# Two classes of rows for the contextual position tables of an attention stage

### What does this kernel compute?

```python
def _cope(q, sim, pos_emb):
    G = jax.nn.sigmoid(sim)
    P = jnp.flip(jnp.cumsum(jnp.flip(G, axis=-1), axis=-1), axis=-1)
    P = jnp.minimum(P, T_MAX - 1)                       # T_MAX = 64
    P_floor = jnp.floor(P)
    ...
    E = jnp.einsum('bnc,ct->bnt', q, pos_emb)
    E_ceil = jnp.take_along_axis(E, P_ceil_i, axis=-1)
    E_floor = jnp.take_along_axis(E, P_floor_i, axis=-1)
    w = P - P_floor
    return w * E_ceil + (1.0 - w) * E_floor

sim = jnp.einsum('bid,bjd->bij', q, k) * scale
sim = sim + _cope(q, sim, pos_emb)
attn = jax.nn.softmax(sim, axis=-1)
out = jnp.einsum('bij,bjd->bid', attn, v)
...
return out @ Wout + b_out
```

### Which lines change?

Rows are put in two classes by whether the sum of the tanh of half their first 96 gate scores (`key`) is above zero. Each class has its own first entry for every block (`FROM`), and both share the number of knots of each block (`KNOTS`). Every block and knot has a table column of its own: 340 columns instead of 96. The tables are the product of q with the mixes of the first class plus the product of `qfast` (q, set to zero for rows of that class) with the difference of the mixes. They are made in two portions, X and Y. The first entries are no longer added to the keys: ScalarE spreads them into `f`, and VectorE adds the slope's term to that. The hinges go from 23 (400 blocks in all) to 14 (276 blocks in all). The reciprocals of the softmax are spread by matmuls against the identity, not by a ScalarE copy and transposes; GpSimd has no work left in the stage; several buffers become single and some jobs move to other slots.

```diff
-PER, RISE = 5, 2
-BLOCKS = (TMAX // RISE)
+PER = 5
+BLOCKS = 32
 TAIL = BLOCKS * PER
-KIND = 3 * BLOCKS
-EARLY = P - 1
+EARLY = 96
+WIDE = TAIL + PER
+FROM = ((0, 2, 4, 6, 8, 10, 12, 14, 16, 18, 20, 22, 25, 27, 29, 31, 33, 34, 36, 38, 40, 42, 44, 47, 49, 51, 53, 55, 57, 59, 61, 62),
+        (0, 2, 4, 7, 9, 11, 14, 16, 19, 21, 24, 26, 29, 31, 34, 36, 39, 42, 45, 47, 50, 52, 54, 56, 59, 61, 62, 62, 62, 62, 62, 62))
+KNOTS = (3, 4, 5, 5, 6, 7, 7, 8, 8, 9, 9, 9, 9, 10, 10, 11, 11, 11, 11, 12, 13, 13, 14, 14, 14, 12, 10, 8, 6, 4, 2, 1)
...
+HINGES, ENTRIES = hinge_blocks()
+NX = ENTRIES // 2
...
         # the slots (turns)
             if t == 0:
-                jobs += [("bc", i - 1, 1, "act")] + [("q", i + 2, h, "act") for h in range(2)]
+                jobs += [("bc", i - 1, 1, "act"), ("q", i + 2, 0, "act")]
             elif t == 1:
-                jobs += [("kt", i + 2, 0, "act"), ("V", i + 2, 0, "act")] + [("gate", i + 2, x, "act") for x in range(6)]
+                jobs += [("q", i + 2, 1, "act"), ("kt", i + 2, 0, "act")]
+                jobs += [("Y", i + 1, x, "act") for x in range(6)] + [("gate", i + 2, x, "act") for x in range(4)]
             elif t == 2:
-                jobs += [("P", i + 2, x, "act") for x in (0, 1)] + [("out", i - 1, x, "act") for x in (2, 3)]
+                jobs += [("key", i + 2, h, "act") for h in range(2)]
             elif t == 3:
-                jobs += [("P", i + 2, x, "act") for x in (2, 3, 4, 5)]
+                jobs += [("V", i + 2, h, "act") for h in range(2)] + [("out", i - 1, x, "act") for x in (2, 3)]
             elif t == 4:
-                jobs += [("bc", i, 0, "act"), ("V", i + 2, 1, "act")]
+                jobs += [("bc", i, 0, "act")] + [("gate", i + 2, x, "act") for x in (4, 5)]
             elif t == 5:
-                jobs += [("tab", i + 2, x, "act") for x in range(4)]
+                jobs += [("P", i + 2, x, "act") for x in range(6)]
             elif t == 6:
-                jobs += [("out", i, x, "act") for x in (0, 1)]
+                jobs += [("X", i + 2, x, "act") for x in range(6)]
             else:
-                jobs += [("k", i + 2, h, "act") for h in range(2)]
+                jobs += [("k", i + 2, h, "act") for h in range(2)] + [("out", i, x, "act") for x in (0, 1)]
...
         # TensorE
+            def key(j):
+                ...
+                for e in range(2):
+                    last = nc.tensor.matmul(w[e * DH:(e + 1) * DH, :], upto[0:EARLY, EARLY - 1:EARLY - 1 + DH], early[0:EARLY, e, h * HB:(h + 1) * HB], start=True, stop=True)
...
             def tables(jA, jB):
-                tiles = range(4 * (x // 2), 4 * (x // 2) + 4)
+                tiles = range(3 * m, min(3 * m + 3, T))
                 ws = [take(j) for j in (jA, jB)]
                 for i, t in enumerate(tiles):
-                    for e, j in enumerate((jA, jB)):
-                        at = slice(e * DH, (e + 1) * DH)
-                        last = nc.tensor.matmul(ws[e][:, i * KIND:(i + 1) * KIND], q[pair % 3][at, t * P:(t + 1) * P],
-                                                pmix[at, TAIL:TAIL + KIND], start=True, stop=True)
+                    for c, by in enumerate((q[pair % 3], qfast)):
+                        for e, j in enumerate((jA, jB)):
+                            at = slice(e * DH, (e + 1) * DH)
+                            last = nc.tensor.matmul(ws[e][:, i * NX:(i + 1) * NX], by[at, t * P:(t + 1) * P],
+                                                    pmix[at, c * ENTRIES + first:c * ENTRIES + first + NX], start=(c == 0), stop=(c == 1))
...
             def spread(j):
                 for i in range(HALF_TILES):
-                    last = nc.tensor.transpose(w[:, i * P:(i + 1) * P], rcb[:, i, :], ident[:, :])
+                    for e in range(2):
+                        last = nc.tensor.matmul(w[e * DH:(e + 1) * DH, i * P:(i + 1) * P], rc[:, i, e:e + 1].to_broadcast([P, DH]),
+                                                ident[:, :], start=True, stop=True)
...
         # ScalarE
+            def class_rows(pair):
+                act.wait_ge(s_cls, 2 * (pair + 1))
+                for e in range(2):
+                    nc.scalar.activation(early[EARLY:P, e, :], late[e * DH + 32:(e + 1) * DH, :], ACT.Copy).then_inc(s_aux, 1)
...
             def table(j):
+                if kind == "X":
+                    if x == 0 and pair >= 2:
+                        act.wait_ge(s_S, 2 * T * (pair - 1))
+                    nc.scalar.activation(f[pair % 2][:, :, e * T + t0:e * T + t1, :],
+                                         each[:, 0:BLOCKS, :].rearrange("p a (t o) -> p a t o", o=1).to_broadcast([P, BLOCKS, t1 - t0, PER]),
+                                         ACT.Copy)
+                    each, first = each[:, BLOCKS:NX, :], BLOCKS
+                nc.scalar.activation(tab[:, first - BLOCKS:first - BLOCKS + each.shape[1], e * T + t0:e * T + t1], each, ACT.Copy).then_inc(s_ra, 1)
...
         # GpSimd
-                nc.gpsimd.tensor_tensor(k[pair % 2][:, 0:TAIL], kg[:, :], pmix[:, 0:TAIL], ALU.add).then_inc(s_kt, 1)
...
         # VectorE
             def first_hinge(pair):
+                for x in range(n1, n0):
+                    last = nc.vector.tensor_tensor(over[:, x, :], over[:, x, :], p2[:, BLOCKS, :, PER - 1], ALU.add)
...
+                whole = f[pair % 2][:, :, :, :].rearrange("p a t r -> p (a t r)")
+                chain.link(nc.vector.tensor_tensor(whole, whole, tmp[:, :], ALU.add))
...
+            def classes(pair):
+                dve.wait_ge(s_ra, number("key", pair, 1))
+                nc.vector.scalar_tensor_tensor(qfast[:, :], late[:, :], 0.0, q[pair % 3][:, :], ALU.is_gt, ALU.mult).then_inc(s_cls, 1)
+                dve.wait_ge(s_cls, 2 * pair + 1)
+                nc.vector.tensor_scalar(late[:, :], late[:, :], above[:, :], None, ALU.is_gt).then_inc(s_cls, 1)
```

More of the change, by code:

```diff
@@ L452, in _ @@
                         transposes(j, z, g, h)
-PER, RISE = 5, 2
-BLOCKS = (TMAX // RISE)
+PER = 5
+BLOCKS = 32
 TAIL = BLOCKS * PER
-KIND = 3 * BLOCKS
-EARLY = P - 1
+EARLY = 96
 LATE = TAIL - EARLY
+WIDE = TAIL + PER
+FROM = ((0, 2, 4, 6, 8, 10, 12, 14, 16, 18, 20, 22, 25, 27, 29, 31, 33, 34, 36, 38, 40, 42, 44, 47, 49, 51, 53, 55, 57, 59, 61, 62),
+        (0, 2, 4, 7, 9, 11, 14, 16, 19, 21, 24, 26, 29, 31, 34, 36, 39, 42, 45, 47, 50, 52, 54, 56, 59, 61, 62, 62, 62, 62, 62, 62))
+KNOTS = (3, 4, 5, 5, 6, 7, 7, 8, 8, 9, 9, 9, 9, 10, 10, 11, 11, 11, 11, 12, 13, 13, 14, 14, 14, 12, 10, 8, 6, 4, 2, 1)
 def hinge_blocks():
[L465 to L478, removed]
+    out, at = [], 2 * BLOCKS
+    for l in range(1, max(KNOTS) + 1):
+        has = [a for a in range(BLOCKS) if KNOTS[a] >= l]
+        out.append((l, has[0], has[-1] + 1, at))
+        at += has[-1] + 1 - has[0]
+    return out, at
+HINGES, ENTRIES = hinge_blocks()
+NX = ENTRIES // 2
+COVER = [max(l for l, a0, a1, at in HINGES if a0 <= a < a1) for a in range(BLOCKS)]
+LIMITED = [max(a + 1 for a in range(BLOCKS) if FROM[c][a] + COVER[a] < TMAX - 1) for c in range(2)]
+LAST_X = max(n for n, (l, a0, a1, at) in enumerate(HINGES) if at < NX)
+FIRST_Y = min(n for n, (l, a0, a1, at) in enumerate(HINGES) if at + a1 - a0 > NX)
 def cope_tables():
@@ L501, in bend @@
         entry(j - 1, w, m)
[L503 to L517, removed]
+    classes = np.zeros((2, TMAX, ENTRIES), np.float32)
+    for c in range(2):
+        for a in range(BLOCKS):
+            first = FROM[c][a]
+            entry(first, 1.0, classes[c, :, a])
+            entry(first + 1, 0.5, classes[c, :, BLOCKS + a])
+            entry(first, -0.5, classes[c, :, BLOCKS + a])
+            for l, a0, a1, at in HINGES:
+                if a0 <= a < a1 and first + l < TMAX:
+                    bend(first + l, -float(l), classes[c, :, a])
+                    bend(first + l, 0.5, classes[c, :, at + a - a0])
+    mixes = np.zeros((TMAX, 2 * ENTRIES + 1), np.float32)
+    mixes[:, 0:ENTRIES] = classes[0]
+    mixes[:, ENTRIES:2 * ENTRIES] = classes[1] - classes[0]
+    entry(TMAX - 1, 1.0, mixes[:, 2 * ENTRIES])
     return upto, most, mixes
@@ L526, in hinge_portions @@
 def hinge_portions():
-    first = BLOCKS
-    total = first + sum(a1 - a0 + 3 for l, a0, a1 in HINGES)
+    first = 2 * BLOCKS + 8
+    total = first + sum(a1 - a0 + 3 for l, a0, a1, at in HINGES)
     out, done, m = [[] for _ in range(T)], first, 0
-    for n, (l, a0, a1) in enumerate(HINGES):
-        if done >= total * (m + 1) / T and m < T - 1:
+    for n, (l, a0, a1, at) in enumerate(HINGES):
+        while done >= total * (m + 1) / T and m < T - 1:
             m += 1
@@ L564, in cope_stage @@
         early, late = sb("early", [P, 2, S]), sb("late", [P, S])
-        p2s = [sb(f"p2_{i}", [P, BLOCKS, 2 * T, PER]) for i in range(2)]
+        qfast = sb("qfast", [P, S])
+        p2s = [sb(f"p2_{i}", [P, BLOCKS + 1, 2 * T, PER]) for i in range(2)]
         f = [sb(f"f{i}", [P, BLOCKS, 2 * T, PER]) for i in range(2)]
```

(135 more changed lines are left out.)

94 lines of the change are left out of this document (51 added, 43 removed).

### What does the profiler show before the change?

How to read it: one execution, slowest core, us unless ns; L and a number is a source line. 1 busy time by engine, 2 the same in 40 slices (tenths; PEclk the granted TensorE clock), 3 DMA queues, 4 the chain that set the end, 5 groups by cost and what they waited for, 6 DMA issues and landing times. The chain is left out here.

```text
span 4708.4 us, 53581 instructions
## 1 busy us (share of the span) xinstructions
PE 3906.9 (83%) x20680; PEld 2456.5 (52%) x20680; DVE 3640.0 (77%) x3312; ACT 2493.8 (53%) x4287; POOL 187.6 (4%) x212
## 2 busy tenths in 40 slices
PE   7998459888899898989899889988988975189991
PEld 3433335555555555555555555555555544056661
DVE  3667399999999999999999999999999974100002
ACT  3455236666666666666666666666666653011110
POOL 2000000000000000000000000000000000500005
PEclk9999679898999988899988899998889986599996
DMA  2000200000000000000000000000000000222213
GB/s 57 1 9 9 68 8 5 5 5 5 5 18 5 6 5 5 5 12 11 5 6 5 5 5 17 5 5 6 5 5 5 5 3 1 71 90 71 71 45 116
DMA packets 86666, 94.11 MB, mean 20 GB/s; under 512 B 19936, under 2 KB 75168, under 8 KB 86432
## 3 DMA queue, kind: packets, MB, share of 16 engines
q1 hardware_dynamic: 76576, 61.53, 4.3%
q0 software_dynamic: 9856, 29.37, 1.9%
HBM read 61.52 MB, written 29.36 MB: 19 GB/s over the span
## 5 line engine op out<-in xcount | busy, mean ns | idle before, releaser
L1102 DVE TENSOR_TENSOR f<-f,tmp 128x2480 f32<-128x2480 f32 (+21 forms) x736 | 1184.1, 1609 | 25.3
L1097 DVE SCALAR_TENSOR_TENSOR tmp<-p,tab 128x2480 f32<-128x2480 f32 (+21 forms) x736 | 1186.0, 1611 | 14.7
L705 PE MATMUL score<-k,q 64*128 64x512 f32 x2048 | 615.2, 721 | 126.9 <-DVE f L1102 126.9
L893 ACT ACTIVATE exT<-bank 128x512 f32<-128x512 f32 x1024 | 544.4, 607 | 271.5 <-PE bank L719 271.3
L1113 DVE TENSOR_REDUCE nmx<-sx 128x1 f32<-128x1024 f32 x512 | 600.3, 1208 | 55.2 <-ACT sx L901 50.9
L719 PE MATMUL bank<-ident,ex 128*128 128x128 f32 x4096 | 543.1, 279 | 120.2 <-ACT exT L893 96.2
L908 ACT ACTIVATE ex<-sx,nmx 128x1024 f32<-128x1024 f32 x512 | 581.8, 1142 | 46.4 <-DVE nmx L1113 46.2
L901 ACT ACTIVATE sx<-score 128x1024 f32<-128x1024 f32 x512 | 509.2, 1021 | 163.5 <-PE score L708 163.0
L719 PEld LDWEIGHTS bank<-ident,ex 128*128 128x128 f32 x4096 | 456.0, 143 | 214.3 <-issue 171.7
L733 PE MATMUL pv<-exT,values 128*64 128x256 f32 x4096 | 474.8, 385 | 6.5 <-DVE prod L1124 5.8
L705 PEld LDWEIGHTS score<-k,q 64*128 64x128 f32 x2048 | 219.5, 222 | 377.0 <-issue 370.4
(11 more groups left out here) (172 smaller groups left out, 4264.6 us busy)
## 6 DMA issues: line engine op xcount, KB each, us to landing
w<-in_L_ffn_w SPq DMA_DIRECT2D x16, 1024.0 KB, 11.5
x<-sorted_rows SPq DMA_DIRECT2D x8, 1024.0 KB, 6.3
sorted_results<-y POOLq DMA_DIRECT2D x8, 1024.0 KB, 10.9
turned_rows<-hT SPq DMA_DIRECT2D x4, 1024.0 KB, 4.3
saved_rows<-rows SPq DMA_DIRECT2D x1, 4096.0 KB, 13.9
hT<-turned_rows SPq DMA_DIRECT2D x4, 1024.0 KB, 5.4
wqk<-in_L_attn_Wq SPq DMA_DIRECT2D x32, 128.0 KB, 2.3
wqk<-in_L_attn_Wkv SPq DMA_DIRECT2D x32, 128.0 KB, 2.5
```

What stands on the lines that cost most here:

```text
L705: last = nc.tensor.matmul(score[e][:, h * HB:(h + 1) * HB], qp[at, t * P:(t + 1) * P], kp[at, h * HB:(h + 1) * HB], start=True, stop=(h == 1))
L893: nc.scalar.activation(exT[:, e, 4 * h:4 * h + 4, t % 2 * P:(t % 2 + 1) * P], w[:, :].rearrange("p (k q) -> p k q", k=4), ACT.Copy).then_i ...
L1097: chain.link(nc.vector.scalar_tensor_tensor(line.rearrange("p (c r) -> p c r", r=PER), p2[:, a0:a1, :, :].rearrange("p a t r -> p (a t) r" ...
L1102: last = nc.vector.tensor_tensor(part, part, line, ALU.add)
```

### What were the times without the change?

| | |
|---|---|
| time, median of 3 | 4711.88 us (4700.56 to 4713.95) |
| profiled execution's own time | 4710.31 us |
| its span | 4708.4 us |
| granted TensorE clock, mean | 0.882 |
| TensorE (PE) busy | 3906.9 us, 83% |
| VectorE (DVE) busy | 3640.0 us, 77% |
| ScalarE (ACT) busy | 2493.8 us, 53% |
| GpSimd (POOL) busy | 187.6 us, 4% |

### Did it help?

Slower: a run takes 8.0% more time than it did.

The changed kernel takes 5082.41 us (median of 4 runs, 5075.64 to 5098.17), 1.0803 times the kernel before (95% interval 1.0776 to 1.083): 376 us more than the 4706.59 us that the kernel before took beside it (median of 4 runs). Its profiled span is 5074.0 us at a mean granted clock of 0.887.

What follows compares the result with a forecast made beforehand. TensorE was taken to bound: 92.2 us a pair plus tables 11.0, class sums about 2.4 and reciprocals about 1 made 106.6. A pair going from 102.6 to about 106.5 us added 125 us over 32 pairs: 4840 us, range 4640 to 5040.

Steps and rivals of the forecast that it cites:

- VectorE from 100 to about 83 us a pair: Attention stage: fewer hinges save VectorE 23.5 us a pair, less some additions; it falls to about 83 us and stops bounding.
- TensorE becomes the bound, and the kernel slower: Attention stage: TensorE, 10 us behind VectorE before, sets the pair's length; a slower kernel was given chance 0.70.
- TensorE's busy time, forecast 106.6 us a pair: Attention stage: 92.2 us a pair before, plus added matmuls for tables, class sums and reciprocals, makes 106.6 us.
- the tables, put at 11.0 us more: Table matmuls on TensorE: 128 records a pair in place of 32, at 115 ns each, add 11.0 us.
- The class sums: New TensorE matmuls in the attention stage: 8 records of 512 columns, about 2.4 us a pair.
- the reciprocals spread by matmuls: Softmax reciprocals spread on TensorE in the attention stage: about 1 us more a pair.
- the sum: TensorE's forecast busy time a pair: 92.2 us before plus tables, class sums and reciprocals, 106.6 us in all.
- I let these two cancel: TensorE in the attention stage: remaining waits for banks and the lower clock (mean 0.90) partly won back together count nothing.
- the forecast 106.5: Attention stage: length of one pair of heads after the change, about 106.5 us against 102.6 before.
- the forecast 4840 us: Whole kernel: 125 us more over 32 pairs gives 4840 us, range 4640 to 5040.
- The way named for the other side: Table matmuls overlap, hidden at 85 ns a record, clock full: pair about 99 us, kernel 4590 us; faster had chance 0.25.

### Why it came out slower, and by more than forecast

**The main cause.** The change took VectorE off the path and made TensorE the engine that sets the length of a pair of heads. In the order that it gave the jobs, TensorE goes idle for 0.60 and 1.26 us in front of the six jobs of gate sums, waiting for ScalarE to empty the three PSUM banks, and from there it runs at half clock for some 18 us of a pair of 116. With only the two value projections moved ahead of those jobs, the changed kernel (below: the reordered run) took 4766.39 us in place of 5082.41, at a granted clock of 0.99 in place of 0.89 in the steady stretch: 316 of the 376 us. With the same projections in the same slot, but behind the sums, it took 5003.39 us, so 237 us hang on what stands in front of the sums. That run also shows that the clock is the price, and not the gap itself: two neighbouring pairs with the same gap took 106.9 us at full clock and 115.3 us where the clock fell, with 11.7 us of idle time in both. What is left against the kernel before, with the clock nearly full, is some 60 us (4766.39 against 4704.04 us), where TensorE's added work and its waits outweigh VectorE's relief. As an estimate of these two: with nine hinges left out of the kernel before and no new work it took 4500.66 us, so the relief is worth about 203 us and the new work costs about 266 us in the better order.

**VectorE from 100 to about 83 us a pair: right.** It is busy 81.1 us of 116.05 (69.9%), and an operation of 2560 elements took 2825 ns as before.

**TensorE becomes the bound, and the kernel slower: right.** In the kernel before, winning back the low clock in the sums gained nothing: with one projection put ahead of them there, the sums ran at full clock and the time was 4732.45 us, not less than before, as TensorE then waited longer for VectorE and for exponentials. With nine hinges left out of the kernel before, 24 us a pair less for VectorE brought only 203 us in all, since TensorE, 89.1 us busy and 8.2 us waiting, then filled the pair of 97.3 us. After the change TensorE's work counts in full: without the second product of the tables the changed kernel took 4890.39 us, 6.0 us a pair less, with the same waits.

**TensorE's busy time, forecast 106.6 us a pair: measured 104.4, but by other terms.** Counted over whole pairs, the tables, put at 11.0 us more at the 115 ns a record of before, cost 7.1 us more (10.85 against 3.72), because the records of the two heads overlap, at 85 ns on average. The class sums cost 1.9 us (forecast 2.4), the reciprocals spread by matmuls 0.9 us more (forecast 1). Against that stand two terms that were not in the sum at all: the gate sums, as many records as before, went from 13.2 to 16.4 us a pair (both their lines), and the projections of q and k from 7.3 to 8.6 us. Most of both is the clock: in the reordered run they take 10.0 and 7.9 us. The wider output of the sums adds nothing: at full clock a record of the gate sums' first line takes 324 ns at 165 columns (reordered run) and at 160 (the kernel before with a projection put ahead).

**"I let these two cancel", the waits for banks and the clock won back: this is the step that failed.** The sum put the waits, less what the clock would give back, at nothing. TensorE's waits were 11.6 us a pair (10.4 before), for the waits for ScalarE lie in its own chain. The clock gave nothing back: 0.89 against 0.90, although TensorE was now the bound. I took a busier engine to mean a higher clock, but its share did not rise, and the share does not tell the clock here: TensorE was busy for 90% before, after and in the reordered run, at 0.90, 0.89 and 0.99. In the reordered run the two came near to cancelling: 94.7 us busy at a clock of 0.99 and 10.5 us of waits are 105.2 us a pair, close to the forecast 106.5. That is partly luck, as 4.5 of the 11.9 us by which busy time lies below 106.6 are the terms for tables, class sums and reciprocals that were put too high. The sum was that of a kernel that keeps its clock, and this order of jobs does not. Over 32 pairs the 9.5 us missed (116.05 less 106.5) are 306 us at the steady stretch's pace, and 234 us at the whole stage's mean of 113.8 us a pair; the time lay 242 us above the forecast 4840 us.

**The way named for the other side,** table records hidden at 85 ns and a full clock, 99 us a pair: in the reordered run both came true, and a pair still took 105.2 us. The 10.5 us of waits for evictions stood in the way. In the changed kernel's own order, with gate and key jobs put between the table jobs, such waits fell by 2.7 us a pair, and the time by 52 us only, to 5030.32 us.

The Trainium skill, "TensorE: Matmul & The Clock Gate", section "A second HAM failure mode: psum-queue depth-cycling", tells of a bfloat16 kernel that cycles through PSUM banks and idles for short times between groups of matmuls, so that the clock swings between its two levels. The trace here agrees, in float32, with gaps of 0.60 and 1.26 us in front of the fall to 0.50.

**What stays open.** Why the clock falls behind a gap in one pair and not in the next is not settled: with the projections behind the sums, the same gap of 1.26 us was followed by a full clock in 12 pairs (0.83 us for four sum records) and by half clock in 18 (1.47 us). Nor was the cost of the new work divided between tables, class sums and waits.

### What carries over to other kernels?

Busy time of TensorE is not its work: before shifting load from another engine onto it, read the granted clock stretch by stretch, count each stretch at half clock as a cost that becomes visible once this engine is the bound, and do not book its return as a gain. When several jobs that need two of three banks stand right behind transposes whose banks are still being emptied, put a job that needs one bank and does a few microseconds of work between them (3.8 us here). Try the order of the jobs before the change is judged: here the same work cost 376 us more than before in one order, and some 60 us in another.

### What did the runs show of the hardware?

Matmuls of 64 rows by 128 for the two heads, 170 columns wide in float32, ran at 72 ns a record at full clock (four records started every 0.29 us), though one record is shown with a mean of over 300 ns: for such overlapping records the mean says little, and the union of their busy time (94.58 us for 1116 records, overlaps counted once, so 85 ns a record) says what they cost. With the value projections ahead of the sums the clock stayed full through gaps of 1.12, 1.25 and 2.40 us around the first portion of the tables (X); in the changed kernel's own order the clock fell behind the same gaps (0.81 from 2154 to 2163 us, with the projections of k at 4.69 us and not 3.63).
